# Criss-cross attention: when the next block's x is asked for and split within the attention passes

### What is the reference?

```python
q = jnp.einsum('oc,bchw->bohw', Wq, x) + bq[None, :, None, None]
k = jnp.einsum('oc,bchw->bohw', Wk, x) + bk[None, :, None, None]
v = jnp.einsum('oc,bchw->bohw', Wv, x) + bv[None, :, None, None]
e_h = jnp.einsum('bchw,bcgw->bhwg', q, k)
e_h = jnp.where(eye[None], NEG_INF, e_h)
e_w = jnp.einsum('bchw,bchv->bhwv', q, k)
attn = jax.nn.softmax(jnp.concatenate([e_h, e_w], axis=-1), axis=-1)
a_h, a_w = attn[..., :H], attn[..., H:]
out_h = jnp.einsum('bcgw,bhwg->bchw', v, a_h)
out_w = jnp.einsum('bchv,bhwv->bchw', v, a_w)
return gamma[0] * (out_h + out_w) + x
```

### Which lines change?

Per block within the passes, SyncE issues the load of the next block's x two units earlier in its order, and VectorE does its subtraction for the next block behind the sum of the fourth unit after the block, where it did so behind the second.

```diff
@@ SyncE, for k in range(UNITS)
                     if more:
-                        for i in blocks_before(k):
+                        for i in blocks_before(k + 2):
                             load_next_x(next_n + i)
                     if k + AHEAD < UNITS:
                         load_values(first + k + AHEAD)
@@ VectorE, for k in range(UNITS)
                     keep_unit(b, b * UNITS + k, ct, rows, u)
-                    for i in blocks_before(k - 1):
+
+                    for i in blocks_before(k - 3):
                         n = (b + 1) * NB + i
                         if n + 1 < B * NB and slot(n + 1) == slot(n):
                             split(n + 1)
```

### What did one profiled run look like?

One profiled execution on the slowest core, in us unless ns is written; L12 is line 12 of the kernel. 1 busy time (PEld: TensorE's weight loads), 2 busy tenths in 40 slices (PEclk: granted clock), 3 DMA queues, 4 the chain that ended last, 5 costly groups with the idle time before them and its releaser, 6 DMA issues.

```text
span 4281.7 us, 68010 instructions
## 1 busy us (share of the span) xinstructions
PE 4070.6 (95%) x27296; PEld 3736.1 (87%) x27296; DVE 2072.9 (48%) x3220; ACT 1090.8 (25%) x1731; POOL 777.7 (18%) x588
## 2 busy tenths in 40 slices
PE   8999999999999999999999999999999999995999
PEld 6888888988898888888889898888988888895999
DVE  2256444664447533474445743466444754447333
ACT  2254111531116211251113411153111621125000
POOL 0035000530007100170003600044000620007000
PEclk9999999999999999999999999999999999997555
DMA  5535899659996599856997589965899659982674
GB/s 185 154 104 186 249 275 273 222 164 277 266 278 213 162 274 274 262 182 203 277 274 221 173 249 276 281 213 173 260 279 274 223 152 282 271 265 99 195 230 164
DMA packets 1002371, 966.99 MB, mean 226 GB/s; under 512 B 55760, under 2 KB 820560, under 8 KB 1002064
## 3 DMA queue, kind: packets, MB, share of 16 engines
q1 hardware_dynamic: 1002064, 962.66, 75.3%
HBM read 632.92 MB, written 329.52 MB: 225 GB/s over the span
## 4 chain that ended last, share of the span: by engine, by line
PE 72%; DMA 13%; DVE 6%; SPq 4%; ACT 2%; issue 2%; POOL 1%; POOLq 0%; DVEq 0%; ACTq 0%
PE ps L370 30%; PE ps L434 27%; DMA x_in<-x_dram 12%; PE ps L378 7%; PE ps L395 3%; PE ps L402 3%; SPq L261 2%; ACT x_hi L480 2%; DVE x_lo L587 2%; DVE e_col L638 1%; DVE e_col L646 1%; SPq L264 1%; DVE sums L658 1%; DVE sums L655 1%; PE ps L424 1%
## 5 line engine op out<-in xcount | busy, mean ns | idle before, releaser
L370 PE MATMUL ps<-w_hi,x_hi 128*128 128x512 f32 x1824 | 760.1, 417 | 15.2 <-DVE x_lo L587 15.2
L595 DVE COPY v_out<-ps 128x512 f32<-128x512 f32 x288 | 198.9, 691 | 1111.1 <-PE ps L370 1111.1
L370 PE MATMUL ps<-w_lo,x_hi 128*128 128x512 f32 x1824 | 736.6, 404 | 0.0
L370 PE MATMUL ps<-w_hi,x_lo 128*128 128x512 f32 x1824 | 735.8, 403 | 0.0
L658 DVE SCALAR_TENSOR_TENSOR sums<-ps,gamma_bv,sums 128x384 f32<-128x384 f32 x768 | 453.1, 614 | 328.0 <-PE ps L434 325.0
L434 PE MATMUL ps<-e_row,ring_a 96*128 96x96 f32 x4096 | 550.6, 300 | 43.9 <-DVE sums L658 36.3
L434 PEld LDWEIGHTS ps<-e_row,ring_a 96*128 96x128 f32 x4096 | 538.9, 216 | 48.7 <-issue 48.4
L655 DVE TENSOR_TENSOR sums<-ps,sums 128x384 f32<-128x384 f32 x768 | 409.8, 555 | 341.7 <-PE ps L434 338.7
L489 ACT ACTIVATE v_out<-ps 128x512 f32<-128x512 f32 x288 | 171.4, 595 | 1483.2 <-PE ps L370 1483.0
L434 PE MATMUL ps<-e_col,ring_a 96*128 96x96 f32 x4096 | 530.2, 294 | 11.3 <-DVE sums L658 8.9
L434 PEld LDWEIGHTS ps<-e_col,ring_a 96*128 96x128 f32 x4096 | 522.7, 211 | 13.2 <-issue 13.1
(11 more groups left out here) (68 smaller groups left out, 5449.5 us busy)
## 6 DMA issues: line engine op xcount, KB each, us to landing
ring_a<-values SPq DMA_DIRECT2D x1024, 192.0 KB, 4.5
values<-v_out SPq DMA_DIRECT2D x576, 256.0 KB, 3.7
sums<-x_dram SPq DMA_DIRECT2D x384, 384.0 KB, 5.9
out_dram<-sums SPq DMA_DIRECT2D x384, 384.0 KB, 4.3
x_in<-x_dram SPq DMA_DIRECT2D x228, 512.0 KB, 6.7
ring_b<-values SPq DMA_DIRECT2D x512, 192.0 KB, 4.7
ring_a<-x_dram SPq DMA_DIRECT2D x60, 512.0 KB, 5.3
keys_queries<-kq_out SPq DMA_DIRECT2D x210, 128.0 KB, 3.7
```

The source lines that it names most:

```text
L370: mm = nc.tensor.matmul(ps[:, V_BANK + t, 0:C], v[p][:, k, at], w[:, k, :], start=(i == 0), stop=(i == 3 * KT - 1))
L595: nc.vector.tensor_copy(v_out[1][:, :], ps[:, V_BANK + 1, 0:C]).then_inc(v_kept[1], 1)
```

### What were the times without the change?

| | |
|---|---|
| median of 3 runs | 4258.83 us (4252.74 to 4310.52) |
| profiled execution: its own time / span | 4283.95 / 4281.7 us |
| mean granted TensorE clock | 0.929 |
| busy PE / DVE / ACT / POOL | 95% / 48% / 25% / 18% |
| DMA queue of the transfers | 962.66 MB, 75.3% of 16 engines' span |
| split of one block: ScalarE L480, VectorE L587 | 1053 ns, 1272 ns |
| sum of one unit: columns L658, rows L655 | 614 ns, 555 ns |
| x_in<-x_dram, 512 KB, median from issue to landing | 6.7 us |

### What was predicted before the run?

The prediction took TensorE, made to wait only by VectorE, as the passes' bound. Waits of 75.8 us plus 95 us of clock gave 171 us; three quarters, 128 us, off 4259 gave 4131 us, range 4080 to 4215.

### Faster or slower?

Run time went down by 3.3%.

The changed kernel takes 4107.93 us (median of 4 runs, 4103.42 to 4112.59); the kernel before, run beside it, 4262.04 us. The ratio is 0.967, 95% interval 0.9626 to 0.9715: faster. (Ratios here leave out runs that were disturbed.)

What follows compares the result with a forecast made beforehand.

Steps and rivals of the forecast that it cites:

- What bounds the passes: In the passes: TensorE is the bound, 0.89 us per attention unit, and only VectorE makes it wait, 75.8 us for column sums.
- Why the sum came late: In VectorE's order: the split, held up by a late x (10.19 us to land), stood ahead of the sum TensorE wanted.
- A wait also costs clock: Behind TensorE's waits in the passes: matmuls run slower, granted clock 0.96 against 1.00 undisturbed, 95 us over seven passes.
- Four microseconds of slack, more than the longest wait: At the next block's x: later split gives about 2.4 us, earlier request up to 1.8, together 4.2, over the 3.8 us wait.
- Full transfers as the strongest way to the other side: In the passes: transfers at share 0.96 make values or x late, clock falls, time near 4225 us; within 2% had 0.27.
- The sum: Over the seven passes: 75.8 us of waits and 95 us of clock, 171 us in all, of which 128 us was forecast.
- the discount: On the 171 us total: only three quarters, 128 us, taken, because some waits have other causes and transfers are near their limit.

### Why was the prediction nearly right, and which step was off?

The change made the kernel 3.3% faster, 4107.93 us against 4262.04 us; 4131 us was forecast, 4080 to 4215 us as the range. The main cause: TensorE waited for a column or row sum of VectorE, because in VectorE's order its half of the next block's split, held up by a late transfer of x, stood ahead of that sum; 84.4 us of such waits are gone, and with them some 100 us of slow clock, most of which had followed them. The time was gained in the seven passes that have blocks of a next image beside them: from the first to the last matmul of each they took 2556.0 us together before and 2378.4 us after.

**What bounds the passes: right.** It was said that TensorE is the bound and that only VectorE's sums make it wait. The waits for sums in the passes, 75.8 us (columns) and 8.6 us (rows), are both zero after the change, and eight units and a block's value matmuls follow each other at 7.12 and 5.51 us.

**Why the sum came late: right, and shown by moving work alone.** It was said that the place of the split in VectorE's order matters, not its cost. A reduction of 4.14 us added 84 times to the changed kernel took it to 4464.57 us behind the second unit after a block, and left it at 4111.66 us behind the split, two units later (one run each).

**A wait also costs clock: right for the waits it was about.** It was said that behind a wait TensorE runs at a lower clock. With that reduction behind the second unit, 84 waits of 1.77 us (148.6 us) made the seven passes 355.8 us longer than with it behind the split, so 207 us, 2.5 us for each, came behind them; around the one that was read the transfers' share was only 0.60 to 0.74. Length decides: a shorter reduction, twice as often, made 161 waits of 0.75 us (120.8 us), and the seven passes 172.3 us longer, 0.3 us beyond each wait. In the trace before, the stretch around a wait of 0.58 us had a clock of 1.00, the one around 0.88 us 0.92, the one around 1.39 us 0.86, and the 5.40 us behind one of 1.91 us 0.50. The place decides too, and that wasn't foreseen: ahead of a block's value matmuls a wait of 1.84 us left the clock at 1.00, and with the later split alone three of 13 waits of 1.25 to 2 us there were followed by the lower clock, against 17 of 18 ahead of a unit before the change. Why isn't shown. The Trainium skill, "TensorE: Matmul & The Clock Gate", section "What's actually happening", says that recent activity sets the clock to one of two levels, 1.2 or 2.4 GHz; by that rule, the traces agree, with 0.50 behind the long wait and 1.00 in undisturbed blocks. It doesn't settle every row here: the eighth image's pass, which has no blocks of a next image and in which TensorE was busy for 326.64 of 326.65 us, ran at 0.50 throughout.

**Four microseconds of slack, more than the longest wait: half wrong.** It was said that the later split gives 2.4 us and the earlier request up to 1.8 us, so that the longest wait of 3.8 us is covered. That took the lateness of x as given. It isn't: the transfers are near full in the passes, and while TensorE waits they catch up. With the long reduction behind the second unit, which makes TensorE wait 148.6 us for a cause that isn't x, ScalarE waited only 54.2 us for x, against 235.4 us in the changed kernel.

With the later split alone the waits for sums vanished, but 48.7 us of new waits stood ahead of the blocks (4156.26 us), where slack of 2.4 us should have left next to nothing; ScalarE's wait for x rose from 269.4 to 450.7 us. With the earlier request alone 32.3 us of waits for sums stayed (4164.19 us). Worked out from the traces, in the two stretches of 320 us from 440 and 940 us, SyncE issued the request for x a median of 1.9 us behind the start of a block before the change, 2.8 us with the later split alone, 0.7 us with the earlier request alone and 1.2 us with both. So the two units (1.8 us) earlier in program order bought 0.7 us in the end. It was said that SyncE would lose some of it where it must wait for the split before. With both parts five requests did, for 2.8 us in all, and none before the change. The rest was SyncE's own work: it came to the request with other issues still in front, a median of 0.1 us ahead. In front of the x that made TensorE wait 1.84 us, issuing one store took SyncE 4.04 us and one load 2.45 us, where the median is 0.5 us; why it took so long isn't shown. The two parts together were still enough, with 11.4 us left ahead of blocks.

**Full transfers as the strongest way to the other side: there, but small.** It was said that full transfers could bring the waits back and hold the time near 4225 us. They went from 266 to 287 GB/s in the first pass, at a share of 1.00, and the median values load took 5.7 us to land instead of 4.5 us. What came back is 11.4 us of waits ahead of blocks, against 84.4 us taken away. No load of values held TensorE up; they are asked for up to eleven units ahead.

**The sum: the discount was the mis-sized term.** 75.8 us of waits and 95 us of clock make 171 us, and three quarters of it, 128 us, was forecast. In the profiled executions the wait for sums fell by 84.4 us and 10.2 us came back ahead of blocks. The granted clock of the seven passes was 0.95 to 0.97 before and 1.00 after; each pass's length times what its clock lacked adds up to 102 us. That is 176 us together, of 177.6 us between the seven passes and 178.2 us between the spans. (The forecast's 95 us came from one stretch of 340 us, which begins 49 us ahead of a pass and ends 71 us before its end; the seven passes took 365 us each on average.) So nearly the whole of the sum was gained there. Between the medians it is 154 us, mostly because the profiled execution before was 22 us above its median. The quarter held back for other causes of the waits and for full transfers should have been about a tenth. The range held.

What stays open: whether the 11.4 us left ahead of blocks would go with a still earlier request wasn't tried, and why a wait of the same length is followed by the lower clock more often ahead of a unit than ahead of a block isn't known.

### What carries over to other kernels?

When the busiest engine waits for an in-order helper, look at what the helper was waiting for in front of that work, and place work that depends on a late transfer where the busy engine has the most slack. Count a wait of TensorE by its length and its place: ahead of attention units 0.75 us cost 0.75 us and 0.3 more, while 1.77 us cost 4.2 us, so the waits there of well over one microsecond are worth more than the profile's wait rows say; ahead of a block of value matmuls ten of 13 waits of 1.25 to 2 us left the clock up. And slack isn't added to a fixed lateness where the transfers are near full, for the waits that go were also the time in which the transfers caught up; ask with each part alone whether the wait only moves.

### What did the runs show of the hardware?

Between attention units a wait of TensorE as short as 0.88 us was already followed by a lower clock (0.92 over the 22 us around it), one of 1.39 us too (0.86 over 25 us), and one of 0.58 us was not (1.00 over 22 us). Ahead of a block of 128 x 512 matmuls one of 1.84 us was not either (1.00 in the 5.80 us behind). At the lower clock these matmuls, which run in 0.39 us, take 0.63 us. A TensorE that never waits isn't always at the upper clock: the eighth image's pass, attention units alone, ran at 0.50 with TensorE busy throughout, 326.65 us long in the changed kernel, and at 0.60 for 279.15 us in the run with the shorter reductions, which stand in the seven passes before it. The transfers of this kernel, most of their packets under 2 KB, reached 314 GB/s in the best fortieth of the changed kernel, where 282 GB/s was the best before; 282 GB/s thus was no ceiling.
